# Adjacency casts moved to GpSimd, score terms reordered, and the fourth layer's row in column pieces: a four-layer graph network on one core

## The chip, the cores and the metric

One core of a Trainium2 chip runs the kernel. TensorE (PE) does matmuls and transposes, VectorE (DVE), ScalarE (ACT) and GpSimd (POOL) do elementwise work, SyncE (SP) and ACT issue the DMAs. The metric is the device time of one execution in microseconds; the median over runs of the same program is quoted.

## The reference

A dense graph of N = 1354 nodes with 64 features and an int32 adjacency matrix, and four layers, each followed by a residual sum and a layer norm:

```python
x = ln(x + L0(x))   # attention, one score per edge; neigh = x[adj] takes row 0 or row 1 only
x = ln(x + L1(x))   # (adj == 1) @ x + x
x = ln(x + L2(x))   # 8 heads: e = S1[i,k] + S2[j,k], k = adj[i,j]; softmax(leaky(e)) @ V; @ Pw + Pb
x = ln(x + L3(x))   # e = s_i + t_j, leaky, masked by adj > 0, softmax @ (x W), elu
```

As adj holds 0 and 1, L0's edge score depends only on whether adj is 1 (all other terms are masked), that is on row 1 of x as the neighbour and on the node itself: one score per node, weighted into a masked sum.

## The kernel before

The nodes are cut into T = 11 tiles of 128 (the last has 74 rows). Everything is ordered by hand: each engine has one list of instructions and semaphores join them, so an instruction that waits holds all that stands behind it on its engine.

**Front (L0).** SP loads x, then the 11 adjacency tiles (128 x 1354 int32, 677 KB each) into a ring of five buffers, STAGE; tile t >= 5 waits until tile t - 5 has been cast (an_ready). ACT casts each tile to bf16 (`cast`, L440) into AN. PE transposes it in 11 blocks (`adj_transposed`, L1074) into PSUM (PSTR, two buffers). The blocks are copied out to AT, column blocks 0 to 7 by DVE (L735; for tiles 8, 9 and 10 by ACT, L447) and blocks 8 to 10 by ACT (L448). PE then sums the features with tile it as rows (`sums0`, L1092, 11 matmuls). PE's order is transpose of tile it, wait for the copies of tile it - 1, sums of it - 1. The hidden layer of L0 is computed beside it, transposed (HID is 64 x 1408, L456), and its scores are 11 small matmuls (L1067) between the sums. DVE finishes each of three groups of tiles (0 to 3, 4 to 7, 8 to 10): sums (`attention_sums`), residual, norm statistics; POOL does the power -0.5 (`rstd`, L333); DVE scales to X[1]. X[1] is split into three bf16 parts for an exact product: groups 0 and 2 on DVE (`thirds`), group 1 by ACT and POOL in turns.

**L1.** `sums1` (L1099) multiplies AT with the three parts, four or three source tiles for all 11 output tiles at a time, so the output of every tile is finished only in the last of three rounds. Between the rounds PE transposes weights (`wts_mm`). ACT writes eight patterns LHS1 (L469).

**Middle (set-up of L2).** PE transposes X[2], folds weights, and makes the score terms AB (`ab`, L1176). ACT copies AB out of PSUM twice, as f32 (AB, L515) and as bf16 (TERMS rows 0 to 31, L516); the rest R1 is taken (chunk 0 on POOL, L386 to L388; chunks 1 and 2 on DVE, L799 to L802) and is split again. `row_of_first` (L1190) makes head 0's row, ACT copies it to ROW0 (L528), POOL adds B0 to get Z tile 0 (`z0`, L342) and then the other tiles (L359).

**Eight heads.** For each tile DVE picks by the adjacency (`pick`, L883, COPY_PREDICATED of the PE result `u1`, L1237, into Z), ACT and DVE apply leaky and exp, PE weighs (L1250). The change touches nothing here.

**L3 (end).** PE transposes X[3] by groups, `scores3` (L1354) makes the scores, DVE and PE find the maxima (L956 to L963, L1381, L1384), and `f_row` (L1360) spreads the target scores over the partitions, 512 columns and two halves at a time. ACT takes the exponential of the first 1024 columns (R3, L621) when two of three rows are there, and DVE's weights (L967) and PE's sums (L1405) follow. `idle_work` (L1045) is a matmul on zeros that nobody reads.

## Time and profile before

| what | us |
|---|---|
| median of 3 runs | 305.93 (303.12 to 306.2) |
| the profiled execution, its own time | 304.52 |
| its span, first to last instruction | 302.3 |
| first layer, until its last sums | 34.8 |
| second layer, until its last sums | 47.1 |
| first pick of head 0 | 61.2 |
| exponential R3 of the fourth layer starts | 274.6 |

The times in the last four lines are from the start of the span. 2.2 us of the profiled execution lie outside the span. In the rows below, a timeline row has the start, the duration from first start to last end, engine, line, operation, tiles, shapes, count, and in brackets the idle time before it with its releaser.

### The profile page before, as it was taken

The page shows a single profiled execution, that of the slowest core. Times are in us where ns is not written, and L with a number is a line of the kernel's source. Part 1 is how long each engine was busy: PE and PEld are TensorE (multiplying, and loading weights), DVE is VectorE, ACT ScalarE, POOL GpSimd, SP SyncE. Part 2 cuts the span into 40 slices and gives each one's busy share as a digit, 9 for nine tenths or more (in the row PEclk, how much of TensorE's full clock was granted, in tenths as well). Part 3 has the DMA queues.
Part 4 walks back from the last instruction along what each step waited for, and adds up shares of the span by engine and source line. Part 5 has one row for each costly group of instructions (what it writes and reads, how often), then busy time and mean ns, then how long its engine had stood idle before and what let it go on. Part 6 is the DMA issues. An engine that isn't in the chain of part 4 may idle for free.

```text
span 302.3 us, 5167 instructions
## 1 busy us (share of the span) xinstructions
PE 276.9 (92%) x2105; PEld 171.9 (57%) x2105; DVE 259.0 (86%) x324; ACT 251.4 (83%) x176; POOL 200.4 (66%) x152
## 2 busy tenths in 40 slices
PE   8899899988969999899899999999999999999980
PEld 3598897554635665555565565466466465553360
DVE  3338838699999999999999999999999996656995
ACT  3879888769969999999999999999999999127620
POOL 8601224599996499789969969969969922122804
PEclk9999999999999999999999999999999999996997
DMA  6997000030200200200200110020000000000002
GB/s 179 392 403 137 3 1 2 8 101 0 94 0 0 92 2 0 94 1 2 91 1 2 55 39 0 11 82 0 2 0 2 0 1 2 0 2 1 0 0 46
DMA packets 7530, 13.98 MB, mean 46 GB/s; under 512 B 5007, under 2 KB 5055, under 8 KB 7508
## 3 DMA queue, kind: packets, MB, share of 16 engines
q1 hardware_dynamic: 7122, 13.64, 13.7%
q8 instruction: 16, 0.26, 0.4%
q10 hardware_dynamic: 386, 0.03, 0.1%
q14 instruction: 6, 0.05, 0.1%
HBM read 13.21 MB, written 0.39 MB: 45 GB/s over the span
## 4 chain that ended last, share of the span: by engine, by line
PE 29%; POOL 28%; DVE 26%; issue 10%; ACT 3%; DMA 2%; SPq 1%; DVEq 0%; POOLq 0%
DVE Z L883 18%; POOL Z L359 16%; POOL Y L367 11%; PE PS L1250 6%; PE PS L1099 3%; PE PS L1405 3%; PE PS L1276 3%; DMA Z<-in_adj_dram 2%; PE PS L1092 2%; DVE BACK L903 2%; DVE Z L967 2%; PE PS L1045 2%; PE PS L1074 1%; PE PS L1237 1%; POOL STAT L333 1%
## 5 line engine op out<-in xcount | busy, mean ns | idle before, releaser
L883 DVE COPY_PREDICATED Z<-AT,PS 128x1354 f32<-128x1354 uint16 x88 | 142.9, 1701 | 1.2
L1250 PE MATMUL PS<-Z,XG 128*64 128x384 f32 (+3 forms) x704 | 132.5, 463 | 0.7 <-ACT Z L563 0.6
L359 POOL TENSOR_SCALAR Z<-ROW,B 128x1354 f32<-128x1354 f32 x87 | 124.0, 1439 | 7.6 <-PE PS L1250 7.2
L1237 PE MATMUL PS<-TERMS,LHS 128*64 128x512 bf16 (+1 forms) x528 | 83.7, 357 | 9.0 <-DVE Z L883 8.5
L1250 PEld LDWEIGHTS PS<-Z,XG 128*64 128x64 f32 (+1 forms) x704 | 63.1, 136 | 34.5 <-issue 20.9
L563 ACT ACTIVATE Z<-Z,NEGC 128x2708 f32<-128x2708 f32 (+1 forms) x34 | 81.0, 2412 | 0.3
L548 ACT ACTIVATE Z<-Z 128x2708 f32<-128x2708 f32 (+1 forms) x32 | 77.2, 2414 | 0.3 <-DVE Z L883 0.3
L1237 PEld LDWEIGHTS PS<-TERMS,LHS 128*64 128x64 bf16 x528 | 37.7, 109 | 45.4 <-DVE Z L883 22.3
L367 POOL TENSOR_TENSOR Y<-Y,BACK 128x704 f32<-128x704 f32 x7 | 36.5, 5217 | 19.5 <-DVE BACK L903 19.5
L333 POOL TENSOR_TENSOR STAT<-STAT 128x4 f32<-128x4 f32 (+2 forms) x11 | 12.0, 1087 | 51.2 <-DVE STAT L699 42.4
L892 DVE SCALAR_TENSOR_TENSOR Z<-Z 128x4062 f32<-128x4062 f32 (+1 forms) x10 | 39.9, 4006 | 0.0
L558 ACT ACTIVATE Z<-Z,NEGC 128x4062 f32<-128x4062 f32 (+1 forms) x10 | 29.8, 2995 | 2.9 <-DVE Z L892 2.9
L1045 PE MATMUL PS<-WARM 128*128 128x512 bf16 (+1 forms) x101 | 22.0, 351 | 1.2 <-DVE WARM L714 1.2
L421 POOL TENSOR_TENSOR Z<-Z,AT 128x1024 f32<-128x1024 f32 (+1 forms) x5 | 8.0, 1609 | 11.1 <-ACT Z L631 10.8
L440 ACT ACTIVATE Z<-Z 128x1354 bf16<-128x1354 int32 (+1 forms) x11 | 14.6, 1327 | 0.9 <-DMA Z<-in_adj_dram 0.8
L967 DVE SCALAR_TENSOR_TENSOR Z<-PS,S,AT 128x330 f32<-128x330 f32 (+1 forms) x17 | 13.8, 892 | 1.7 <-ACT PS L621 1.7
L1045 PEld LDWEIGHTS PS<-WARM 128*128 128x128 bf16 x101 | 8.4, 105 | 10.5 <-issue 5.7
L1092 PE MATMUL PS<-XS,AT 128*128 128x193 bf16 x121 | 12.2, 248 | 2.3 <-ACT AT L448 1.0
L1405 PE MATMUL PS<-Z,XG 128*64 128x512 f32 (+3 forms) x88 | 14.1, 470 | 0.1
L1276 PE MATMUL PS<-PROJ,NUM 128*128 128x130 f32 x84 | 11.0, 281 | 2.4 <-DVE Z L883 2.4
L1276 PEld LDWEIGHTS PS<-PROJ,NUM 128*128 128x128 f32 x84 | 9.9, 190 | 5.0 <-issue 5.0
L1092 PEld LDWEIGHTS PS<-XS,AT 128*128 128x128 bf16 x121 | 9.8, 98 | 3.4 <-issue 2.2
(188 smaller groups left out, 254.2 us busy)
## 6 DMA issues: line engine op xcount, KB each, us to landing
Z<-in_adj_dram SPq DMA_DIRECT2D x10, 677.0 KB, 7.5
ROW<-a_rows_dram SPq DMA_DIRECT2D x7, 677.0 KB, 3.9
Z<-in_adj_dram SPq DMA_DIRECT2D x1, 338.5 KB
X<-in_x_dram SPq DMA_DIRECT2D x1, 320.0 KB
out_dram<-Y SPq DMA_DIRECT2D x1, 256.0 KB
ROW<-in_L_gnn_Qw_dram SPq DMA_DIRECT2D x1, 128.0 KB
ROW<-in_L_gnn_Kw_dram SPq DMA_DIRECT2D x1, 128.0 KB
ROW<-in_L_gnn_Vw_dram SPq DMA_DIRECT2D x1, 128.0 KB
```

The lines of the kernel that those rows point to most:

```text
L359: nc.gpsimd.tensor_scalar(Z[:, t, 0:N], ROW0[h % 2][:, :], 1.0, B0[:, t, h:h + 1], ALU.mult, ALU.add).then_inc(z0_ready, 1)
L367: nc.gpsimd.tensor_tensor(Y[:, :, :], Y[:, :, :], BACK[:, 0:T, 0:D], ALU.add).then_inc(num_added, 1)
L548: nc.scalar.activation(Z[:, lo:hi, 0:N], Z[:, lo:hi, 0:N], ACT.Prelu, alpha=0.2).then_inc(leaky_act, 1)
L558: nc.scalar.activation(Z[:, a:b, 0:N], Z[:, a:b, 0:N], ACT.Exp, bias=NEGC[:, h:h + 1]).then_inc(p_ready, 1)
L563: nc.scalar.activation(Z[:, a:b, 0:N], Z[:, a:b, 0:N], ACT.Exp, bias=NEGC[:, h:h + 1]).then_inc(p_ready, 1)
L883: nc.vector.copy_predicated(Z[:, t, 0:N], AT[:, t, 0:N].bitcast(U16), U[g % 2]).then_inc(z_ready, 1)
L892: nc.vector.scalar_tensor_tensor(Z[:, a:b, 0:N], Z[:, a:b, 0:N], 0.2, Z[:, a:b, 0:N], ALU.mult, ALU.max).then_inc(leaky_dve, 1)
L1045: mm(PS[:, bank, lo:hi], WARM[:, 0:P], WARM[:, 0:hi - lo], start=True, stop=True)
L1092: ins = mm(PSN0[:, it % SLOTS, 0:W0], AT[:, j, it * P:(it + 1) * P], XS[0][:, j, :], start=j == 0, stop=j == T - 1)
L1237: ins = mm(U[g % 2][half * D:half * D + D, c:c + w], LHS1[:, h, t * P + half * D:t * P + half * D + D], TERMS[:, c:c + w], start=True, sto ...
L1250: ins = mm(out_ap, XG[0:k, t, :], lower(t, 6 * n + part, 6 * n + part + 2 * tiles - 1), start=first, stop=last)
L1276: ins = mm(back_banks(h)[:, b // 3, b % 3 * 2 * W2:(b % 3 + 1) * 2 * W2], NUM2[:, b * P:(b + 1) * P], PROJ[:, h, :], start=True, stop=True)
```

## The change

- **x** is loaded in three parts (10 x 128 rows, 64 rows, 10 rows) and the last adjacency tile in two: 64 rows as before, and the last 16 rows of the matrix into partitions 58 to 73 of a spare area (LHS1, heads 6 and 7), issued ahead of tile 9. The weight loads wait until tile 9 has landed.
- **Casts**: tiles 0, 1 and 9 stay on ACT; tiles 2 to 8 and 10, and the 10 last rows by themselves, are cast on POOL, in order, each waited for. ACT takes all 11 blocks of the copies of tiles 4 to 7, 9 and 10; DVE has blocks 0 to 7 of tiles 0 to 3 and 8.
- **Hidden layer**: it is made with nodes on partitions (HID is 128 x 11 x 64); the score is a product and a reduction on DVE, and the 11 score matmuls go. The neighbour's part is added to the bias row of FC1.
- **Splits of X[1]**: groups 0 and 1 by ACT and POOL in turns, group 2 on DVE. PE starts the second layer after the split of group 0; its last rounds are reordered so that tiles 0 to 3 are finished first.
- **Middle**: the transpose of X[2] group 0 stands ahead of the weight folds. ACT copies the bf16 term first; R1 of chunks 1 and 2 is taken by DVE out of PSUM; chunk 1's second split is on POOL. The last chunk of Z tile 0 is made by ACT out of PSUM (`first_z`). Idle matmuls stand between the `b0` and row steps. Two constants of POOL (1.22 and 0.29 us) are made later.
- **End**: the row of the fourth layer is made in pieces of 256 columns, set between the other steps in place of some idle matmuls.

```diff
+WHOLE = LAST // 16 * 16
+BOTH_ON_ACT = (4, 5, 6, 7, 9, 10)
+CAST_ON_POOL = (2, 3, 4, 5, 6, 7, 8, 10)
@@ SP @@
+            sp.dma_start(X[0][0:WHOLE, T - 1, :], x[(T - 1) * P:(T - 1) * P + WHOLE, :]).then_inc(x_in, 16)
+            sp.dma_start(X[0][WHOLE:LAST, T - 1, :], x[(T - 1) * P + WHOLE:N, :]).then_inc(x_in, 16)
             for t in range(T):
                 if t >= STAGES:
-                    sp.wait_ge(an_ready, t - STAGES + 1)
+                    wait_cast(sp, t - STAGES)
+                if t == T - 2:
+                    sp.dma_start(LAST_ROWS[LAST - 16:LAST, :], adj[N - 16:N, :]).then_inc(tail_in, 16)
+                rows = WHOLE if t == T - 1 else P
+                sp.dma_start(STAGE[0:rows, t % STAGES, :], adj[t * P:t * P + rows, :]).then_inc(adj_in[t], 16)
+            sp.wait_ge(adj_in[T - 2], 16)
@@ POOL @@
+            def cast(t):
+                pool.wait_ge(adj_in[t], 16)
+                rows = WHOLE if t == T - 1 else P
+                alone(nc.gpsimd.tensor_copy(AN[0:rows, t, 0:N], STAGE[0:rows, t % STAGES, :]), an_pool)
+            def group_rest(n):
+                lo, hi = GROUPS[n]
+                pool.wait_ge(mid_hi, n + 1)
+                nc.gpsimd.tensor_tensor(RES[:, lo:hi, :], X[1][:, lo:hi, :], XS[1][:, lo:hi, 0:D], ALU.subtract).then_inc(mid_rest, 1)
+                pool.wait_ge(mid_mid, n + 1)
+                alone(nc.gpsimd.tensor_tensor(XS[1][:, lo:hi, 2 * D:3 * D], RES[:, lo:hi, :], XS[1][:, lo:hi, D:2 * D], ALU.subtract), mid_split)
+            for t in range(2, 9):
+                cast(t)
+            pool.wait_ge(tail_in, 16)
+            alone(nc.gpsimd.tensor_copy(AN[WHOLE:LAST, T - 1, 0:N], LAST_ROWS[WHOLE:LAST, :]), an_tail)
+            cast(10)
             rstd(0, *GROUPS[0])
+            group_rest(0)
             rstd(1, *GROUPS[1])
+            group_rest(1)
             rstd(2, *GROUPS[2])
@@ ACT @@
             cast(0)
             cast(1)
+            block_copied(0, False)
             act.wait_ge(hid_mm, 1)
+            nc.scalar.activation(HID[:, :, :], OWN, ACT.Prelu, alpha=0.01).then_inc(hid_read, 1)
+            block_copied(1, False)
+            pattern(0)
+            block_copied(2, False)
+            pattern(1)
+            nc.scalar.activation(WROW[:, :], SC[:, 2, :], ACT.Exp).then_inc(score_exp, 1)
+            block_copied(3, False)
+            for t in range(4, 8):
+                block_copied(t, True)
+            cast(9)
+            block_copied(8, False)
+            block_copied(9, True)
+            block_copied(10, True)
+            group_hi(0)
+            group_mid(0)
+            pattern(2)
+            pattern(3)
+            group_hi(1)
+            group_mid(1)
@@ DVE @@
             block_copied(0)
             block_copied(1)
+            weighted()
             block_copied(2)
+            scores()
             block_copied(3)
             attention_sums(0)
             residual_sums(0)
             cen0 = variances(0)
+            block_copied(8)
             attention_sums(1)
+            dve.wait_ge(chain, cen0)
+            scaled(X[1], *GROUPS[0]).then_inc(x_ready, 1)
@@ PE, second layer @@
-            pe.wait_ge(x_ready, 1)
+            pe.wait_ge(mid_split, 1)
             sums1(range(0, T), 0, 4)
...
+            sums1(range(0, 6), 4, 8)
+            sums1(range(0, 4), 8, T)
+            sums1(range(6, 8), 4, 8)
+            sums1(range(4, 8), 8, T)
+            sums1(range(8, T), 4, 8)
+            sums1(range(8, T), 8, T)
@@ PE, middle @@
             ab(1)
             ab(2)
+            idle_work(7, 2)
             b0(0)
+            idle_work(7, 2)
+            b0(1)
+            idle_work(7, 2)
             row_of_first(0)
             b0(2)
+            idle_work(7, 2)
             row_of_first(1)
             row_of_first(2)
@@ PE, end @@
             scores3(0)
+            f_part(0, 0, 256)
+            idle_work(1, 1)
             x_transposed(1, X[3], 1)
             idle_work(1, 1)
             x_transposed(1, X[3], 2)
+            idle_work(1, 2)
             scores3(1)
             scores3(2)
+            f_part(0, 256, 512)
             pe.wait_ge(max3_ready, 1)
             tr(PS[0:2, 6, 0:P], MX3[:, 0:2], IDF[:, :]).then_inc(max3_mm, 1)
+            idle_work(4, 1)
+            f_part(1, 0, 256)
             pe.wait_ge(max3_ready, 2)
             mm(PS[:, 6, P:P + 2], ONES[0:2, :], DG3[:, :], start=True, stop=True).then_inc(max3_mm, 1)
+            f_part(1, 256, 512)
+            idle_work(4, 2)
+            f_part(2, 0, 512)
```

## Rows read from the trace of the kernel before

**Rows 1.** The page: span and busy time of each engine.
```profile
span 302.3 us, 5167 instructions
PE 276.9 (92%) x2105; PEld 171.9 (57%) x2105; DVE 259.0 (86%) x324; ACT 251.4 (83%) x176; POOL 200.4 (66%) x152
```
**Rows 2.** A stretch: length, busy (count) by engine, clock, DMA share, GB/s.
```profile
13.10:34.80 21.70, 20.24 (x245) 18.61 (x246) 13.43 (x46) 19.12 (x25) 1.81 (x2) 1.00 0.71 228
```
**Rows 3.** A stretch of 2 us in the front, the same columns.
```profile
16.00:18.00 2.00, 2.00 (x27) 1.90 (x26) 0.29 (x1) 1.67 (x3) 0.00 (x0) 1.00 1.02 422
```
**Rows 4.** The chain that ended last, front: start, length, what.
```profile
2.70 7.21 DMA Z<-in_adj_dram
...
11.18 1.41 ACT HID L456
...
15.03 0.98 PE PS L1067 x8
```
**Rows 5.** Timeline of ACT in the front.
```profile
23.49 1.32 ACT L440 ACTIVATE Z<-Z 128x1354 bf16<-128x1354 int32 x1
...
30.90 1.01 ACT L447 ACTIVATE AT<-PS 128x1024 bf16<-128x1024 bf16 x1
31.81 0.49 ACT L448 ACTIVATE AT<-PS 128x384 bf16<-128x384 bf16 x1
```
**Rows 6.** Timeline of PE in the first and second layer.
```profile
31.06 0.79 PE L1074 MATMUL PS<-IDB,Z 128*128 128x128 bf16 x11
...
33.68 1.10 PE L1092 MATMUL PS<-XS,AT 128*128 128x193 bf16 x11 [0.19 <-issue]
34.62 3.86 PE L1099 MATMUL PS<-XS,AT 128*128 128x192 bf16 x44
...
46.83 0.24 PE L1102 MATMUL PS<-XS,TWICE 128*128 128x192 bf16 x1
```
**Rows 7.** POOL's groups by shape: count | busy us, mean ns | idle before.
```profile
L386 POOL TENSOR_TENSOR Z<-Z,TERMS 32x512 f32<-32x512 f32 x1 | 1.1, 1149 | 0.5 <-ACT TERMS L516 0.5
...
L393 POOL COPY XG<-X 128x693 f32<-128x693 f32 x1 | 0.8, 757 | 0.0
...
L387 POOL CAST Z<-Z 32x512 bf16<-32x512 f32 x1 | 0.6, 602 | 0.1
```
**Rows 8.** Timeline of DVE in head 0.
```profile
79.29 7.75 DVE L892 SCALAR_TENSOR_TENSOR Z<-Z 128x4062 f32<-128x4062 f32 x1
```
**Rows 9.** Timeline of POOL in the same time.
```profile
77.26 5.54 POOL L359 TENSOR_SCALAR Z<-ROW,B 128x1354 f32<-128x1354 f32 x4
83.39 4.91 POOL L359 TENSOR_SCALAR Z<-ROW,B 128x1354 f32<-128x1354 f32 x1 [0.59 <-PE PS L1250]
```
**Rows 10.** Timeline of DVE, finishing group 0 and reading the second layer.
```profile
24.33 0.41 DVE L753 TENSOR_TENSOR NRM<-NRM,STAT 128x256 f32<-128x256 f32 x1
...
44.78 0.96 DVE L841 TENSOR_REDUCE CEN<-PS 128x256 f32<-128x768 f32 x1 [2.94 <-PE PS L1102]
```
**Rows 11.** Timeline of POOL, its last constant and the split of group 1.
```profile
12.51 0.29 POOL L328 COPY PICK<-SEL 128x128 bf16<-128x128 bf16 x1
...
37.11 0.66 POOL L373 TENSOR_TENSOR RES<-X,XS 128x256 f32<-128x256 f32 x1 [1.97 <-ACT XS L476]
```
**Rows 12.** The chain that ended last, middle and end of the kernel.
```profile
50.38 0.97 PE PS L1176 x2
...
60.58 0.55 POOL Z L342
...
270.13 1.01 PE PS L1360 x4
...
272.68 1.93 PE PS L1360 x4
```
**Rows 13.** A stretch of PE near the end: length, busy (count), granted clock.
```profile
272.00:273.00 1.00, 1.00 (x5) 0.50 0.00 0
```

More of the change, by code:

```diff
@@ L233, in graph_kernel, with wait_cast @@
         elu_in, elu_exp, out_done = sem("elu_in"), sem("elu_exp"), sem("out_done")
+        def wait_cast(engine, t):
+            on_pool = sum(u <= t for u in CAST_ON_POOL)
+            if t in CAST_ON_POOL:
+                engine.wait_ge(an_pool, on_pool)
+            else:
+                engine.wait_ge(an_ready, t + 1 - on_pool)
         block = ctx.enter_context(nc.Block())
@@ L263, in _ @@
                 sp.wait_ge(lo_first, 1)
-                for s, (ready, count) in enumerate(((hi_ready, chunks), (mid_ready, chunks), (lo_ready, chunks - 1))):
+                for s, (ready, count) in enumerate(((hi_ready, chunks), (mid_ready, chunks), (lo_first, chunks - 1))):
                     if count > 0:
                         sp.wait_ge(ready, count)
+                    if part == 1 and s == 2:
+                        sp.wait_ge(lo_ready, 1)
                     sp.dma_start(LHS1[96 + s:97 + s, :, lo:hi], TERMS[32 * s + 3 * H:32 * s + 4 * H, lo:hi]).then_inc(b1_in[part], 16)
-            sp.wait_ge(hi_ready, len(CHUNKS))
+            sp.wait_ge(ab_sb, len(CHUNKS))
             sp.dma_start(a0_rows[:, :], AB[0:H, :]).then_inc(a0_out, 16)
@@ L454, in _ @@
             act.wait_ge(hid_mm, 1)
-            act.wait_ge(near_sb, 1)
-            nc.scalar.activation(HID[:, :], OWN, ACT.Prelu, bias=NEAR[:, 0:1], alpha=0.01).then_inc(hid_read, 1)
-            block_copied(0, False)
-            for t in range(2, T):
-                cast(t)
-                block_copied(t - 1, t - 1 in BOTH_ON_ACT)
-                if t == 5:
-                    act.wait_ge(score_dif, 1)
-                    nc.scalar.activation(WROW[:, :], SC[:, 2, :], ACT.Exp).then_inc(score_exp, 1)
@@ new lines, in _, with group_hi, group_mid @@
+            cast(9)
+            block_copied(8, False)
+            def group_hi(n):
+                lo, hi = GROUPS[n]
+                act.wait_ge(x_ready, n + 1)
+                nc.scalar.activation(XS[1][:, lo:hi, 0:D], X[1][:, lo:hi, :], ACT.Copy).then_inc(mid_hi, 1)
+            def group_mid(n):
+                lo, hi = GROUPS[n]
+                act.wait_ge(mid_rest, n + 1)
+                nc.scalar.activation(XS[1][:, lo:hi, D:2 * D], RES[:, lo:hi, :], ACT.Copy).then_inc(mid_mid, 1)
@@ L483, in _, with fold_copies @@
             nc.scalar.activation(WT[:, :], PS[0:D, 1, 384:384 + D], ACT.Copy).then_inc(wts_sb, 1)
-            for h in range(2, H):
+            for h in range(4, H):
                 pattern(h)
-            act.wait_ge(fold_mm, 1)
-            nc.scalar.activation(W32[:, :], PS[0:W2, 0, 320:320 + 4 * H], ACT.Copy)
-            nc.scalar.activation(SW[:, 0:1], PS[0:D, 0, 361:362], ACT.Copy)
-            nc.scalar.activation(SW[:, 2:3], PS[0:D, 0, 361:362], ACT.Copy, scale=-1.0)
-            nc.scalar.activation(SW[:, 1:2], PS[0:D, 0, 360:361], ACT.Copy).then_inc(fold_sb, 1)
+            def fold_copies():
+                act.wait_ge(fold_mm, 1)
+                nc.scalar.activation(W32[:, :], PS[0:W2, 0, 320:320 + 4 * H], ACT.Copy)
+                nc.scalar.activation(SW[:, 0:1], PS[0:D, 0, 361:362], ACT.Copy)
+                nc.scalar.activation(SW[:, 2:3], PS[0:D, 0, 361:362], ACT.Copy, scale=-1.0)
+                nc.scalar.activation(SW[:, 1:2], PS[0:D, 0, 360:361], ACT.Copy).then_inc(fold_sb, 1)
             def v_copy():
@@ L1198, in projections @@
                 ins.then_inc(proj_mm, 1)
+            pe.wait_ge(wts_sb, 1)
             x_transposed(0, X[2], 0)
+            for half in range(2):
+                for c in range(4):
+                    mm(PS[0:W2, 0, 320 + half * 2 * H:320 + (half + 1) * 2 * H], QKT[:, 4 * half + c, :],
+                       AW[:, :, half, c, :], start=c == 0, stop=c == 3)
+            mm(PS[0:D, 0, 360:362], WT[:, :], A3[:, :], start=True, stop=True)
+            pe.wait_ge(fold3_set, 2)
+            mm(PS[:, 0, 384:384 + D], FOLD3[:, :], W3S[:, :], start=True, stop=True).then_inc(fold_mm, 1)
             v_folded()
@@ L1355, in scores3, with f_part @@
                 ins.then_inc(st_mm, 1)
-            def f_half(n, half):
+            def f_part(n, lo, hi):
                 c, w = CHUNKS[n]
-                ins = mm(PSflat[half * D:half * D + D, c:c + w], FREP[:, half * D:half * D + D], XT[0:D, c:c + w], start=True, stop=True)
-                if half == 1:
+                for half in range(2):
+                    ins = mm(PSflat[half * D:half * D + D, c + lo:c + min(hi, w)], FREP[:, half * D:half * D + D],
+                             XT[0:D, c + lo:c + min(hi, w)], start=True, stop=True)
+                if hi >= w:
                     ins.then_inc(f_mm, 1)
-            def f_row(n):
-                f_half(n, 0)
-                f_half(n, 1)
             pe.wait_ge(f_rows, 1)
```

211 lines of the change are left out of this document (99 added, 112 removed).

## The prediction

> **What bounds the kernel now.** I read the page first: no engine is busy all the time, DVE 86%, ACT 83%, POOL 66% [rows 1]. So I went by stages. From 61.2 us on, the eight heads run in a fixed pattern that the change doesn't touch; whatever is saved ahead of the first pick moves them earlier by the same amount. Three places are changed: the front and second layer (to 47.1), the middle (to 61.2), the row of the fourth layer (270 to 274.6).
>
> In the front the last sums end at 34.78 [rows 6]. PE is busy 20.24 of 21.7 us, but ACT 19.12 too [rows 2]: ACT casts every tile (1.32) and copies blocks, 0.49 a tile or 1.01 + 0.49 where it has both [rows 5]. The chain of waits goes through the first tile's DMA, the hidden layer on ACT (1.41), and the score matmuls of PE (0.98 for four of them) [rows 4]. PE's need without scores is 0.61 + 1.05 = 1.66 us a tile (0.79 and 1.10 with the modelled end of the last matmul) [rows 6]. The DMA moves 0.42 MB per us at full share in the front [rows 3], 1.65 us for a tile of 0.693 MB. So there are three paces close together: DMA 1.65, PE 1.66, ACT 1.32 + 0.49 to 2.8. Before, ACT and the scores set the end, and the data is there earlier: with tile 1 landed at 9.91 [rows 4], tile 8 can be there at 9.91 + 7 x 1.65 = 21.5, tile 9 at 23.1 and tile 10 at 24.2 (adding its 0.40 MB of halves and tail).
>
> **A. First layer.** ACT loses eight casts (10.6 us), gets five of the 1.01 copies in place of three, and is no bound. POOL gets ten casts, counting the 10-row one, which is as long along its rows as a whole one. POOL's cast of int32 isn't in the trace. Nearest rows: 512 elements f32 to bf16 in 0.602, 693 f32 copied in 0.757 [rows 7]; that is 0.155 / 181 = 0.86 ns an element, 0.602 + 842 x 0.86 = 1.33 us for 1354. The bound above is POOL's two-input operation, 1.149 for 512 [rows 7], scaled by length 3.0 us. I take 1.35 (one input, one output, as the cast row), plus 0.1 for the wait on its own semaphore: 1.45, under the DMA's 1.65. POOL is free at 11.2 (its constants end at 12.8 now [rows 11], less the 1.5 moved), and from 13.1 on it had only two operations in this layer [rows 2]. So casts follow the landings: tile 8 cast at 21.5 + 1.45 = 23.0, the ten rows at 24.4, tile 10 at 25.9.
>
> Now what the casts share with DVE. In head 0 a DVE operation with two SBUF inputs, issued at 79.29, lasted 7.75 us, to 87.04; POOL had run back to back to 77.26 + 5.54 = 82.80, and 87.04 - 82.80 is 4.24; POOL's next one, started at 83.39, took 4.91 instead of 1.38 and ended 1.26 after DVE did [rows 8, 9]. The two exclude each other for whole instructions, and the one behind waits through all that is queued in front. In the front POOL idles today; after the change it casts in 85% of the time in which DVE finishes group 0. Four of those DVE operations have two SBUF inputs (the scale factor, the product L753 of 0.41 [rows 10], the residual sum, the centring). Each waits for the cast that is running, never more than one, since POOL's waits leave a gap between casts: about 1.0 on average, and gives POOL 0.4 of delay. DVE's chain for group 0 starts at 18.3, when the sums of tile 3 are done, and takes 4.0 of work + 4 x 1.0 = 8.0: 26.3. Behind it on DVE stands the copy of tile 8's blocks (0.69), and PE's sums of tile 8 wait for that: they end at 28.1. POOL's last cast slips by 4 x 0.4 to 27.5; transposes 0.8, both copies on ACT 1.5, sums 1.1 follow: 30.9. The first layer ends 3.9 us earlier (34.8 to 30.9). Were the exclusion free, it would end at 29.3, 5.5 earlier; that is the bound on the good side.
>
> The Trainium skill has the same exclusion as a rule (SBUF — State Buffer, Who interferes with whom): a VectorE instruction with two SBUF inputs and a GpSimd instruction that reads SBUF need the same ports, and the second to issue is blocked until the first is done. By that rule the four operations wait as taken here, and the copies out of PSUM do not; the trace agrees in the 4.91 of rows 9.
>
> Small terms at nothing: the x loads (the adjacency lands after them), the hidden layer's 22 passes (about as long as the 2.6 of now, ahead of the second cast at 11.3), product and reduction of the score on DVE (1.7 us, while DVE waits 2 to 3 us per tile for PE), 0.5 us of constants. If the cover were gone, the 1.7 of DVE would come on.
>
> **B. Second layer.** Now its first round starts at once, since DVE split group 0 long before. After the change the split of group 0 stands on ACT behind the copies of tile 10 (29.8) and on POOL behind all casts (27.5) and the power (1.08): two casts of 0.42 on ACT, a difference of 0.66 on POOL [rows 11] and a second one like it, and the hand-overs: 2.4 us, so PE starts at 32.2 rather than 34.7. One round of 44 matmuls is 3.7, the weight transposes 1.2: 37.1. Group 1's split ends at 36.3 (two patterns of 1.3, then the same turns), so it is in time. POOL's power for group 2 stands behind it: 37.2, DVE's scale and four steps 1.9: 39.1, as PE ends its 24 matmuls at 39.1. The other 64 take 5.4: 44.5, against 47.1 (the end of rows 6). 2.6 us of the 3.9 are left. Tiles 0 to 3 are done at 40.6, not 44.7 [rows 10], so their norm (3.7 us) is done at 44.4, just as PE is free.
>
> **C. Middle.** Taken from the end of the sums. Transpose ahead of the folds, no idle matmul: `ab(0)` starts 2.97 behind instead of 50.38 - 47.08 = 3.30 [rows 12]. Then `ab(2)` ends 4.45 later as now (7.4), four pairs of idle matmuls at 0.43, `b0` 0.85 + 0.80 + 0.57, rows 0.22 each: row 1 is there at 11.8. ACT copies it in 0.6, POOL adds in 0.65: 13.05. The third chunk, now 0.55 on POOL behind the copy [rows 12], is on ACT out of PSUM at 12.9. First pick at 13.1 instead of 14.14: 1.0 saved. The rests of chunk 1 (POOL 1.9, done 1.4 before its row is asked for) and SP's three TERMS copies (issued from POOL's chunk 0, 51.5 - 2.6 + 4.0, some 0.3 from being late) are covered; if not, 0.5 is lost.
>
> **D. Fourth layer.** Today row 0 (1.01) stands between the scores and the transpose of the maxima, though the maxima are ready after 0.5, and row 1 (1.93) runs after them, at clock 0.50, half of full 2.4 GHz, [rows 12, 13]. PE had been busy with many short matmuls before the fall. Pieces take half of row 0 and half of row 1 off this path: 0.4 and 1.0 us, and 0.3 is given back where the half row 1 runs at half clock past the maxima. R3 starts 1.1 earlier. If the clock stays at 1.00 there it is 2.3; if it falls earlier, 0.5.
>
> **Sum.** 2.6 + 1.0 + 1.1 = 4.7. Span 302.3 - 4.7 = 297.6. The profiled execution took 304.52, 2.2 outside its span, and the median of the runs is 305.93, 1.4 above it. I predict the median at 305.9 - 4.7 = 301.2.
>
> **Rivals.**
> 1. POOL is the bound: a cast of about 2.0 us, between the two bounds. Tile 8's is done at 11.7 + 7 x 2.1 = 26.4, the ten rows at 28.5, tile 10's at 30.6; split of group 0 at 35.2. Nothing is left of the front; C and D leave 1.7: 304.2. For it: nobody has shown int32 here. Against it: the cast row and the copy row lie on one line. The Trainium skill (GPSIMD Engine Reference, Elementwise — side-by-side cycle accounting) has a best case of 1.8 cycles an element for a tight loop, 2.0 us for 1354 at 1.2 GHz; by that the time would be the 304.2 of this rival, and rows 7 show less for the casts there are. Chance 0.13.
> 2. It ends slower: POOL's casts at the price of its two-input operation, 3.0 us [rows 7]. Tile 10's cast is done at 11.7 + 9 x 3.1 = 39.6, the split of group 0 at 44.2 against a start at 34.7: 9.5 lost, 2.1 regained, 313. Each 0.1 on a cast costs 0.9; the sign turns at 2.2 us. Chance 0.06.
> 3. Also slower, another place: DVE is starved by POOL, as in rows 8, where it waited through three instructions and 3.5 us. With 3.5 for each of four operations the copy of tile 8's blocks comes at 36, the first layer ends at 39: 3 + 1.3 lost, 2.1 regained, 308. It decides from 1.9 us a wait. Against it: POOL's z0 don't wait for anything there, the casts do. Chance 0.07.
> 4. The change is neutral at most places: the front's gain is used up by the new hand-over on ACT and POOL and by late weight loads (they start after 23 us; the last must land by 36), C and D lose to their covers; 1.5 us are left, 304.4. Chance 0.12.
>
> My forecast has 0.62. Its own range is 298.5 to 303. The whole range, with the good bound (5.5 instead of 3.9 in A, 2.3 in D, some 2.7 more) and rivals 1 and 4: 298.5 to 305.3. About 1% (3.1 us) is what a measurement of this kernel can tell. Faster by over 1%, below 302.9: the forecast and a little of 1 and 4, 0.68; within: 0.19; slower: 2 and 3, 0.13.
>
> **What would show it.** POOL's cast at 1.3 to 1.45 us (A right; at 2 rival 1, at 3 rival 2); DVE's operations of group 0 lengthened to about 1.4 each (near 0.4: A's good bound; over 3: rival 3); last sums of the first layer at 31, first round of the second at 32.2, its last matmul at 44.5; first pick at 57.6; R3 at 269.9, with the clock beside it; the two steps of row 0 and row 1 [rows 12] shorter. I am wrong if the cast is slow, or if ACT or POOL has the split of group 0 later than 34.

## The result, and the profile after

Over 19 executions of each, the changed kernel takes 302.65 us in the median and the kernel before 305.72. The medians differ by 3.1 us; the ratio, taken over the least disturbed executions of both, is 0.988 (95% interval 0.985 to 0.991), or 3.7 us. One program's executions differ by some 6 us (299.6 to 305.7 for the changed one), so medians over all executions are compared below, with a 95% interval of their difference from resampling in brackets where it decides something, and single profiles serve to find places. For the change itself that is 3.1 us (1.4 to 4.5). The profiled execution took 299.94 us.

The page of the changed kernel, which answers to [rows 1]:

```profile
span 298.2 us, 5187 instructions
PE 272.8 (91%) x2107; PEld 171.1 (57%) x2107; DVE 256.3 (86%) x317; ACT 245.5 (82%) x175; POOL 215.5 (72%) x165
```

The span is 4.1 us shorter; 15 us of work have moved onto POOL and 6 us off ACT. Where the 4.1 us came from is best seen by marks that both kernels have (us from the span's start; the last sums' end is start plus length of the last matmul):

| mark | before | after | gained so far |
|---|---|---|---|
| first layer's last sums end | 34.78 | 32.30 | 2.5 |
| second layer's first round starts | 34.62 | 33.44 | 1.2 |
| second layer's last matmul ends | 47.08 | 46.22 | 0.9 |
| first pick | 61.22 | 59.71 | 1.5 |
| third pick | 64.83 | 64.13 | 0.7 |
| long DVE operation of head 0 ends | 87.04 | 84.42 | 2.6 |
| last scaled sums of the heads | 247.12 | 244.50 | 2.6 |
| R3 is read | 274.63 | 270.56 | 4.1 |

The timeline of POOL in the front of the changed kernel (start, length, engine, line, operation, out<-in, count, idle before and what ended it):

```profile
16.03 1.32 POOL L344 CAST Z<-Z 128x1354 bf16<-128x1354 int32 x1 [0.35 <-DMA Z<-in_adj_dram]
17.69 1.32 POOL L344 CAST Z<-Z 128x1354 bf16<-128x1354 int32 x1 [0.34 <-DMA Z<-in_adj_dram]
21.46 1.32 POOL L344 CAST Z<-Z 128x1354 bf16<-128x1354 int32 x1 [2.46 <-DMA Z<-in_adj_dram]
23.76 1.32 POOL L344 CAST Z<-Z 128x1354 bf16<-128x1354 int32 x1 [0.98 <-DMA Z<-in_adj_dram]
25.14 1.31 POOL L402 CAST Z<-LHS 10x1354 bf16<-10x1354 int32 x1
26.85 1.31 POOL L344 CAST Z<-Z 64x1354 bf16<-64x1354 int32 x1 [0.40 <-DMA Z<-in_adj_dram]
28.24 1.05 POOL L349 TENSOR_TENSOR STAT<-STAT 128x4 f32<-128x4 f32 x1
31.55 0.65 POOL L395 TENSOR_TENSOR RES<-X,XS 128x256 f32<-128x256 f32 x1 [2.26 <-ACT XS L515]
32.73 0.66 POOL L397 TENSOR_TENSOR XS<-RES,XS 128x256 bf16<-128x256 f32 x1 [0.53 <-ACT XS L521]
```

The cast costs 1.31 us, against 1.35 taken. Up to tile 6 (17.69) casts follow each other at the DMA's 1.66 us a tile; then POOL waits 2.46 us for tile 7 and 0.98 for tile 8. After the casts it still has the power (L349) and, behind two turns with ACT, the split of group 0.

The timeline of PE around the hand-over, which answers to [rows 6]:

```profile
29.64 1.10 PE L1174 MATMUL PS<-XS,AT 128*128 128x193 bf16 x11
31.20 1.10 PE L1174 MATMUL PS<-XS,AT 128*128 128x193 bf16 x11 [0.45 <-issue]
33.44 3.87 PE L1181 MATMUL PS<-XS,AT 128*128 128x192 bf16 x44 [1.15 <-POOL XS L397]
...
45.97 0.24 PE L1184 MATMUL PS<-XS,TWICE 128*128 128x192 bf16 x1
```

PE now idles 1.15 us between the layers, where it went straight on before.

The stretches of the front in the changed kernel (length, busy and count by engine, clock, DMA share, GB/s), which answer to [rows 3]:

```profile
16.00:20.00 4.00, 4.00 (x57) 3.87 (x56) 2.15 (x6) 3.07 (x6) 2.63 (x2) 1.00 1.03 410
20.00:22.00 2.00, 1.53 (x21) 1.26 (x18) 1.86 (x11) 1.69 (x3) 0.54 (x1) 1.00 1.01 268
22.00:24.00 2.00, 1.17 (x18) 1.17 (x19) 1.12 (x2) 0.34 (x1) 1.02 (x2) 1.00 0.95 249
```

The DMA engines are as busy as ever from 20 us on (share 1.01 and 0.95), but move 268 and 249 GB/s instead of 410.

The long DVE operation of head 0, its successor, and POOL beside it, in the changed kernel, which answer to [rows 8, 9]:

```profile
78.63 5.79 DVE L976 SCALAR_TENSOR_TENSOR Z<-Z 128x4062 f32<-128x4062 f32 x1
84.34 1.68 DVE L967 COPY_PREDICATED Z<-AT,PS 128x1354 f32<-128x1354 uint16 x1
```
```profile
74.33 1.70 POOL L436 TENSOR_TENSOR Y<-X,PBB 128x704 f32<-128x704 f32 x1
76.01 11.05 POOL L381 TENSOR_SCALAR Z<-ROW,B 128x1354 f32<-128x1354 f32 x5
```

5.79 us instead of 7.75, with the same work: it waited less for POOL. That alone is 1.96 of the 4.1 us, and nothing in the change touches it.

### The profile page after: what moved, and what is told of

Read it like the earlier page. It is cut to its first block, busy times and chain, and to the rows that moved or that the text cites. A ratio compares the mean times of both kernels' runs of the same rounds, so it can differ in the third digit from the quotient of the medians.

```text
span 298.2 us, 5187 instructions
## 1 busy us (share of the span) xinstructions
PE 272.8 (91%) x2107; PEld 171.1 (57%) x2107; DVE 256.3 (86%) x317; ACT 245.5 (82%) x175; POOL 215.5 (72%) x165
## 4 chain that ended last, share of the span: by engine, by line
PE 28%; POOL 27%; DVE 25%; issue 8%; DMA 6%; ACT 3%; SPq 1%; DVEq 0%; POOLq 0%
DVE Z L967 18%; POOL Z L381 14%; POOL Y L389 9%; PE PS L1330 9%; DMA Z<-in_adj_dram 6%; PE PS L1356 4%; PE PS L1489 3%; PE PS L1317 2%; PE PS L1129 2%; DVE Z L1051 2%; DVE BACK L987 2%; PE PS L1181 2%; POOL STAT L349 1%; PE PS L1437 1%; PE PS L1239 1%
## 5 line engine op out<-in xcount | busy, mean ns | idle before, releaser
L1317 PE MATMUL PS<-TERMS,LHS 128*64 128x512 bf16 (+1 forms) x528 | 84.9, 362 | 7.3 <-DVE Z L967 6.3
L389 POOL TENSOR_TENSOR Y<-Y,BACK 128x704 f32<-128x704 f32 x7 | 36.5, 5217 | 19.5 <-DVE BACK L987 19.5
L976 DVE SCALAR_TENSOR_TENSOR Z<-Z 128x4062 f32<-128x4062 f32 (+1 forms) x10 | 37.9, 3810 | 0.0
L349 POOL TENSOR_TENSOR STAT<-STAT 128x4 f32<-128x4 f32 (+2 forms) x11 | 11.9, 1079 | 26.3 <-DVE STAT L771 22.2
L1129 PE MATMUL PS<-WARM 128*128 128x512 bf16 (+1 forms) x99 | 21.1, 343 | 1.2 <-DVE WARM L786 1.2
L344 POOL CAST Z<-Z 128x1354 bf16<-128x1354 int32 (+1 forms) x8 | 10.5, 1314 | 5.1 <-DMA Z<-in_adj_dram 5.1
L1129 PEld LDWEIGHTS PS<-WARM 128*128 128x128 bf16 x99 | 8.1, 107 | 10.2 <-issue 6.6
L1181 PE MATMUL PS<-XS,AT 128*128 128x192 bf16 x121 | 11.5, 246 | 1.3 <-POOL XS L397 1.1
```

The lines of the kernel that those rows point to most:

```text
L389: nc.gpsimd.tensor_tensor(Y[:, :, :], Y[:, :, :], BACK[:, 0:T, 0:D], ALU.add).then_inc(num_added, 1)
L976: nc.vector.scalar_tensor_tensor(Z[:, a:b, 0:N], Z[:, a:b, 0:N], 0.2, Z[:, a:b, 0:N], ALU.mult, ALU.max).then_inc(leaky_dve, 1)
L1129: mm(PS[:, bank, lo:hi], WARM[:, 0:P], WARM[:, 0:hi - lo], start=True, stop=True)
L1317: ins = mm(U[g % 2][half * D:half * D + D, c:c + w], LHS1[:, h, t * P + half * D:t * P + half * D + D], TERMS[:, c:c + w], start=True, sto ...
```

## The experiments

All medians are over all executions of the kernel in the row. The kernel before was run again beside each series and stands at 305.5 to 305.7 in every one; the changed kernel was run in the first series only. "Return" is the end of the long DVE operation in head 0, "tail" the stretch from the last scaled sums to the reading of R3. The times are from each kernel's one profile, the medians from 4 to 19 executions. The clock falls listed are those ahead of the last scaled sums and in the tail (start, length); each is a stretch at 0.50.

| kernel | median us (executions) | layer 2 ends | long DVE op | return | tail | clock falls |
|---|---|---|---|---|---|---|
| before | 305.72 (19) | 47.08 | 7.75 | 87.04 | 27.51 | 271.2, 6.8 |
| changed | 302.65 (19) | 46.22 | 5.79 | 84.42 | 26.06 | 62.7, 3.4 |
| act_casts | 306.31 (10) | 50.74 | 5.74 | 88.92 | 26.06 | 67.2, 3.4 |
| half_loads | 301.77 (4) | 44.15 | 7.76 | 83.71 | 27.48 | 267.9, 6.8 |
| no_last_rows | 302.70 (10) | 44.61 | 7.53 | 84.79 | 27.19 | 55.9, 3.4; 86.6, 3.4; 270.9, 10.2 |
| early_rows | 300.45 (6) | 46.30 | 5.11 | 84.86 | 26.06 | 49.6, 3.4 |
| handover | 302.73 (12) | 47.87 | 4.45 | 84.67 | 27.19 | 26.9, 3.4; 64.4, 3.4; 269.2, 10.2 |
| before_gap | 302.72 (12) | 46.83 | 5.08 | 84.14 | 27.70 | 268.1, 10.2 |
| after_gap | 300.18 (6) | 45.61 | 5.30 | 84.08 | 26.37 | 61.5, 6.8; 269.7, 6.8 |
| warm_gap | 304.42 (12) | 45.80 | 5.39 | 84.55 | 27.48 | 57.1, 3.4; 268.8, 6.8 |
| tail_only | 306.13 (6) | 47.63 | 5.54 | 88.09 | 26.60 | 58.4, 6.8; 273.4, 6.8 |
| front_only | 302.87 (12) | 47.42 | 7.77 | 88.63 | 27.53 | 13.4, 3.4; 51.0, 3.4; 272.8, 6.8 |
| gap_old_end | 299.00 (6) | 46.14 | 5.15 | 83.11 | 26.33 | none |
| end_filled | 301.76 (12) | 45.68 | 4.86 | 83.19 | 27.89 | 56.9, 3.4; 268.6, 10.2 |

### The front: what the casts are worth, and what bounds it now

**act_casts** puts the casts of tiles 2 to 8 back on ACT, each ahead of the copies of the tile before it (a part of the edit):

```
-CAST_ON_POOL = (2, 3, 4, 5, 6, 7, 8, 10)
+CAST_ON_POOL = (10,)
...
             for t in range(4, 8):
+                cast(t + 1)
                 block_copied(t, True)
```

> The changed kernel with the casts of tiles 2 to 8 back on ScalarE, each ahead of the copies of the tile before it; the last tile's casts stay on GpSimd. Theory: ScalarE then has 10 casts of 1.32 and six copies of 1.01 beside the 0.49 ones in the front, 1.32 + 1.01 + 0.49 = 2.8 us a tile from tile 4 on, and is the bound: the last sums of the first layer end 4 to 6 us later than 32.3, ratio to before about 1.005. Rival: the landings of the adjacency bound the front whoever casts; then they end at 33 to 34, ratio 0.993.

ACT against POOL in the first layer, act_casts (same columns as the stretches above; its layer ends at 36.83):

```profile
13.00:34.80 21.80, 16.57 (x206) 14.15 (x206) 11.95 (x34) 21.15 (x27) 3.67 (x3) 1.00 0.60 201
```

ACT is busy 21.15 of 21.80 us and PE 16.57: ACT is the bound. The first layer ends 4.5 us later than in the changed kernel, the second layer's last matmul too (50.74 against 46.22), and the median is 3.7 us higher (2.0 to 6.9). So without the moved casts nothing of the front's gain is left: with the larger share of the block copies and the casts both on ACT, the second layer ends 3.7 us later than in the kernel before, and the median is 306.3 against 305.7. That the moved casts are enough by themselves is not shown: no run has them without the new way to the scores, which took the 11 score matmuls off PE.

**half_loads** moves half of each tile's bytes and casts that half twice, so it works on another matrix (a part of the edit):

```
-STAGE[0:rows, t % STAGES, :], adj[t * P:t * P + rows, :]
+STAGE[0:rows, t % STAGES, 0:HALF], adj[t * P:t * P + rows, half_at(t):half_at(t) + HALF]
```

> The changed kernel with half the columns of each adjacency tile loaded and read twice by the casts (every cast is as long as it was; the matrix is another one, so the rest of the computation works on other numbers). Theory: from tile 7 on the front waits for landings (2.46, 0.98, 0.86 and 0.40 us in the profile); with half the bytes those waits go, GpSimd's own pace of 1.31 + 0.1 us a tile or TensorE's 1.55 is left, and the last sums end at 28 to 29.5 instead of 32.3. Rival: the exclusion of GpSimd and VectorE, or ScalarE's copies, bound it, then no more than 1 us is gained.

The second layer ends 2.07 us earlier, at 44.15. When the data is there, what was predicted for the second layer (44.5) is met, with the exclusion of DVE and POOL in place. So 2 us of the late end of the front are a matter of landings. The expectation asked for more: the first layer ends at 30.26, not at 28 to 29.5, and PE is busy 16.42 of the 17.30 us before that, which points to PE as the next bound. The median, over four executions, is 0.9 us below the changed kernel's (from 6.1 below to 1.7 above), which tells nothing.

**no_last_rows** leaves the ten last rows' transfer and cast out; **early_rows** keeps them, but issues the transfer ahead of tile 4 and casts ahead of tile 7, where POOL idled (it also has the wait in head 1 described below; the edit of the transfer):

```
-                if t == T - 2:
+                if t == 4:
                     sp.dma_start(LAST_ROWS[LAST - 16:LAST, :], adj[N - 16:N, :]).then_inc(tail_in, 16)
```

> The changed kernel without the load of the matrix's last 16 rows and without their cast on GpSimd (rows 64 to 73 of the last tile keep the ones that were set before). Theory: GpSimd's 1.31 for ten rows lies in its waits for landings, but the load of 16 rows goes to few partitions and delays tiles 9 and 10; the last sums end at most 0.5 us earlier. Rival: the ten-row cast sets the end of the front; then they end 1.3 us earlier.

> The changed kernel with the wait of POOL in head 1, and the transfer of the last ten rows issued ahead of tile 4 instead of tile 9, with POOL's conversion of them ahead of tile 7's, where it stands idle 2.46 us for that tile's last packets. Nothing is left out. Theory 1 (the ten rows' conversion of 1.31 us stands in the chain of POOL's last conversions): without those rows altogether the second layer's sums ended at 44.6 against 46.2, so here they end at 44.8 to 45.2 and the median is 1 to 1.5 us below that of the run with the wait alone. Theory 2 (the late packets bound the chain, whatever POOL does before): 46 us again, and no gain.

Without the rows the second layer ends at 44.61, 1.6 us earlier, though the median stays (302.70 against 302.65, from 3.2 below to 2.0 above); with the rows early it ends at 46.30, no earlier at all. POOL's casts in early_rows:

```profile
20.99 1.38 POOL L404 CAST Z<-LHS 10x1354 bf16<-10x1354 int32 x1
22.43 2.97 POOL L344 CAST Z<-Z 128x1354 bf16<-128x1354 int32 x2
26.26 1.31 POOL L344 CAST Z<-Z 64x1354 bf16<-64x1354 int32 x1 [0.85 <-DMA Z<-in_adj_dram]
```

The ten rows are out of the way, POOL still waits 0.85 us for the last half tile, and neither sets the end. The end hangs on tile 9, the one late tile whose cast stayed on ACT. The chain of the changed kernel that ended last, around it (start, length, what):

```profile
16.08 9.82 DMA Z<-in_adj_dram
...
25.92 1.34 ACT Z L476
27.31 0.79 PE PS L1156 x11
28.10 0.94 PE PS L1174 x11
29.04 0.63 PE PS L1156 x11
29.69 1.02 ACT AT L487
```

ACT casts tile 9 the moment that it has landed, PE waits 0.45 us for this cast and transposes, does the sums of tile 8, and transposes tile 10 without a wait: POOL has had tile 10 ready since 28.16, ahead of its turn at 28.88. The trace has the marks that each transfer leaves on its semaphore (16 to a tile; the tile is usable at the 16th), and they agree:

| kernel | tile 7, 15th mark | tile 7, 16th | tile 9, 16th | tile 10, 16th | layer 2 ends | after tile 9 | after tile 10 |
|---|---|---|---|---|---|---|---|
| changed | 19.11 | 21.34 | 25.90 | 26.73 | 46.22 | 20.3 | 19.5 |
| after_gap | 19.09 | 20.38 | 25.29 | 26.11 | 45.61 | 20.3 | 19.5 |
| gap_old_end | 18.65 | 20.02 | 25.85 | 26.55 | 46.14 | 20.3 | 19.6 |
| no_last_rows | 19.65 | 20.22 | 24.28 | 25.14 | 44.61 | 20.3 | 19.5 |
| early_rows | 19.62 | 21.14 | 25.32 | 26.14 | 46.30 | 21.0 | 20.2 |
| half_loads | 15.30 | 15.45 | 20.44 | 20.69 | 44.15 | 23.7 | 23.5 |

In four kernels the second layer ends 20.3 us after the last mark of tile 9, wherever that falls. In early_rows 0.7 more go by: POOL's cast of tile 7 now stands behind that of the ten rows, PE waits 1.17 us for it, ACT's copies of tile 7 come later, and ACT, behind them, begins tile 9's cast only at 26.00. So the ten rows' new place saved nothing and cost 0.7. The 1.6 us of no_last_rows are a landing of tile 9 that much earlier; the 85 KB left out are 0.2 us of it at 410 GB/s, and changed and after_gap, with the same loads, differ by 0.6 themselves.

Two things make the landings late. The rate falls, as seen above. And from tile 7 on (in early_rows from tile 6) the 16th mark is late: in the changed kernel by 2.2 us for tiles 7 and 8, 1.8 for tile 9 and 1.0 for tile 10. An instruction fetch of 16384 bytes goes through one DMA engine at about that time (at 17.31 in the changed kernel, lasting 1.07 us; 16.65 in early_rows). That the fetch causes it is not shown: it explains one microsecond and not two, the trace doesn't tell which of the 16 it shared, and with fetches of about the same length the 16th mark of tile 7 is only 0.6 us late in no_last_rows and 0.2 in half_loads.

**handover** gives DVE the whole split of group 0 (as in the kernel before), ahead of the copy of tile 8's blocks, and POOL the power ahead of tile 8's cast:

```
             for t in range(2, 8):
                 cast(t)
+            rstd(0, *GROUPS[0])
+            cast(8)
...
             cen0 = variances(0)
+            input1(0, cen0)
             block_copied(8)
```

> The changed kernel, but GpSimd's power for group 0 stands ahead of its cast of tile 8, and VectorE splits group 0 in its idle time ahead of tile 8's blocks, as the kernel before did. Theory: the second layer's first round no longer waits for the casts and for ScalarE's copies of tile 10, and starts 1.1 us earlier (33.4 to 32.3), and the whole kernel gains 0.7 to 1.1 us against the changed one, ratio to before 0.985. Rival: group 1's split sets the second layer's end anyway; then the first round starts earlier and the last sums still end at 46.2, ratio 0.988.

The median is 302.73 against 302.65: nothing (from 1.7 below to 2.2 above). The pause between the layers is gone, but it went into the first layer, whose sums end at 35.09, and the second layer ends 1.7 us later, at 47.87. The expectation and its rival, which left that end at 46.2, both missed this. DVE there:

```profile
24.90 1.55 DVE L781 TENSOR_TENSOR X<-CEN,STAT 128x256 f32<-128x256 f32 x1 [1.01 <-POOL STAT L349]
26.49 1.29 DVE L732 CAST XS<-X 128x256 bf16<-128x256 f32 x1
27.82 1.46 DVE L733 TENSOR_TENSOR RES<-X,XS 128x256 f32<-128x256 f32 x1
29.31 0.30 DVE L734 CAST XS<-RES 128x256 bf16<-128x256 f32 x1
29.64 0.43 DVE L735 TENSOR_TENSOR XS<-RES,XS 128x256 bf16<-128x256 f32 x1
```

Three operations take 1.55, 1.29 and 1.46 us while POOL casts from 24.86 to 29.00 with hardly a gap; right after, their like take 0.30 and 0.43. That is 1.0 to 1.1 us of wait each, the price that the prediction put on the exclusion. It holds for the cast L732 too, though that has one input only. PE waited 2.42 us for tile 8 in the same time, and the clock fell at 26.9. So this order does not give the hand-over's 1.15 us back: here the split lies beside POOL's casts. Other orders were not tried.

### Head 0: the wait of DVE for POOL

**before_gap** and **after_gap** add one thing to the old and the new kernel: in head 1 POOL waits, after each of its first eight `z0`, until that is written.

```
+                if h == 1 and t < 8:
+                    pool.wait_ge(z0_ready, h * T + t + 1)
```

> The kernel before, with GpSimd waiting for its own result after each of the first eight tiles of head 1, which leaves a gap of some 0.1 us between them. Theory: VectorE's first leaky (7.75 us, 4.24 of it work) waits for GpSimd's run of instructions without a gap, and takes the shared ports at the first gap: it takes at most 5.7 us, and the time falls by 1.5 to 2.0 us, ratio 0.994. Rival: the two share the ports in some other way, or GpSimd wins each gap; then it still takes 7 to 8 us and the gaps add up to 0.8 us that nobody waits for, ratio 1.000.

> The changed kernel, with one thing more: in head 1, POOL waits for each of its first eight z0 tiles to be written before it goes on, so that the first long DVE leaky of head 0 finds a moment in which POOL holds nothing. Theory 1 (the front's gain and the gain of this wait are two things that add): before with the same wait stood at 302.7 against 305.6, so the changed kernel goes from 302.7 to about 300, and in the profile the long DVE operation takes about 5 us and the stretch from the end of the second layer's sums to DVE's return 37 us or less, against 38.2. Theory 2 (the changed kernel already meets POOL in the better phase, 5.79 us against 7.75, so that most of its own gain is that phase): it stays within 1 us of 302.7, and above the 301.

The DVE rows of before_gap, and then of after_gap:

```profile
79.06 5.08 DVE L894 SCALAR_TENSOR_TENSOR Z<-Z 128x4062 f32<-128x4062 f32 x1
```
```profile
78.78 5.30 DVE L978 SCALAR_TENSOR_TENSOR Z<-Z 128x4062 f32<-128x4062 f32 x1
```

With the wait the operation takes 4.86 to 5.30 us in all five kernels that have it; without, 4.45 to 7.77 in the other nine, with no relation to what was changed. The old kernel goes from 305.5 to 302.7 (2.8 us, 1.7 to 4.0, about as much as the change itself brings), and its one profile agrees: DVE returns 2.9 us earlier, 84.14 against 87.04. The two sets of times overlap (300.9 to 303.9 with the wait, 300.1 to 307.8 without), and the best time is no better: what goes is the long half. That fits a wait whose length is a matter of phase.

The new kernel goes from 302.65 to 300.18 (2.5 us, 0.1 to 5.2, over six executions). Its profiles don't show this gain, as the one without the wait had met POOL well already (5.79 against 5.30; DVE returns 0.3 us earlier). With POOL's pauses the operation is 0.6 to 1.1 us longer than the 4.24 of its work, so DVE gets in at the next pause; in [rows 8] it waited 3.5. As both kernels gain, the change's own worth is not this wait: with the wait on both sides it is 302.72 to 300.18, 2.5 us (0.1 to 4.6). But in the one pair of profiles [rows 8] it makes up half of the difference.

### The end and the clock

**tail_only** is the old kernel with the new end, **front_only** the new one with the old end, **gap_old_end** the latter with POOL's wait, to be compared with after_gap. The edit is the same in all three: the fourth layer's rows in two column halves and the order of the steps around them.

> The kernel before, with only the fourth layer's row cut into column pieces. Theory: the end of the change is worth 1.4 us by itself (in the traces the exponential R3 starts 27.86 us after the last exchange of the heads before, 26.43 after it in the changed kernel), so the ratio to before is 0.995, and TensorE's granted clock stays at 1.00 around the maxima. Rival: the piecing costs as much as it saves and the 1.4 us came only from the clock, which happened to fall in one profile; then the ratio is 1.000 and the clock falls to 0.50 here too.

> The changed kernel with the row of the fourth layer made whole, as before. Theory: what is left is the front and the middle (1.5 us at the first pick) and the wait of VectorE's first leaky in head 0 (7.75 us before, 5.79 after): together 2.6 us, ratio 0.991. Rival: the wait in head 0 was an accident of one profile; then only 0.7 to 1.5 us are left, ratio 0.995 to 0.998, and that instruction takes 7 to 8 us in the profile.

> The same with the fourth layer's rows and the order of the steps around them as before, so that only the end differs from the run beside it. Theory 1 (the new end is worth 1.45 us, but only in executions in which TensorE's clock has not fallen before the rows are read): the stretch from the last scaled sums to the reading of the rows is 27.5 us with the clock falling some 24 us into it, and over many executions the median is 0.3 to 1.2 us above that of the new end. Theory 2 (the new end's extra work ahead of the maxima gives back all it gains): the two medians are within 0.3 us.

The new end on the old kernel: 306.13 against 305.5 (from 0.2 below to 1.8 above). The old end on the new one: 302.87 against 302.65; with the wait, 299.00 (all six between 298.1 and 299.5) against 300.18 (298.0 to 302.8). In three pairs the new end never gains, though its profile showed 1.45 us; none of the three differences is clear of the spread. front_only gained 2.6 us on the kernel before, as expected, though its long operation took 7.77 us, as its rival had it.

The tails in the table sort themselves by one thing only, whether and when the clock falls before R3: old end 26.33 without a fall, 27.51 to 27.70 with one; new end 26.06 (three times) without, 27.19 to 27.48 with an early one, 26.37 and 26.60 with a fall within the last 1.4 us. Like with like, the pieces are worth 0.27 us where the clock holds, and next to nothing where it falls 24.1 us after the last scaled sums (27.48 against 27.51). The page's difference of 1.45 was that the clock happened to hold. The stretches of gap_old_end, then of after_gap, in the same place:

```profile
266.00:270.00 4.00, 3.70 (x20) 1.31 (x20) 2.25 (x8) 1.05 (x4) 0.00 (x0) 1.00 0.01 4
270.00:274.00 4.00, 2.82 (x14) 0.72 (x12) 3.24 (x3) 3.94 (x5) 1.00 (x1) 1.00 0.01 2
```
```profile
266.00:270.00 4.00, 3.77 (x29) 2.47 (x30) 1.27 (x7) 0.33 (x3) 0.00 (x0) 0.97 0.02 4
270.00:274.00 4.00, 4.00 (x14) 0.86 (x10) 3.20 (x4) 3.69 (x6) 0.00 (x0) 0.50 0.01 2
```

PE's busy share before is about the same (3.70 and 3.77 of 4.00); one stays at 2.4 GHz, one goes to 1.2. Two runs tried to hold the clock with dummy work: **end_filled** adds a matmul of 512 columns after the first and the second group of scores, **warm_gap** three in the pause of the middle.

```
             scores3(0)
+            idle_work(1, 1)
```
```
             u1(0, 0)
+            pe.wait_ge(row_sb, 1)
+            idle_work(6, 3)
```

> The changed kernel with the wait of POOL in head 1, and two matmuls of 512 columns on dummy data more, one after the first and one after the second group of the fourth layer's score matmuls (three columns each), which stand 1.7 us long before the place where the granted clock falls in four of six profiles of the new end. Theory 1 (the clock falls because of the thin stretch): it stays at 1.00 from 258 us to the reading of the rows, that stretch takes 26.06 us plus at most 0.4 instead of 27.5, and the median is 0.5 us or more below the run beside it. Theory 2 (the fall comes from somewhere else, and whether it comes is a matter of phase): the clock falls again some 24 us after the last scaled sums, and the median is 0.2 to 0.4 us above.

> The changed kernel with three idle matmuls in the 0.7 us in which TensorE waits for the rows between its first two tiles of head 0. Theory: the granted clock fell to 0.50 from 62.8 to 66 because of this pause, and the first third tile was picked 0.7 us late; with the pause filled the clock stays at 1.00 and 0.5 to 0.7 us are gained, ratio 0.986. Rival: the clock does not fall in most executions, or falls all the same; then the ratio stays 0.988.

Neither showed that it can. In end_filled the clock falls at 268.6 all the same, and the median is 1.6 us above after_gap (from 1.2 below to 3.7 above). In the profile of warm_gap the clock fell at 57.1, 2.7 us ahead of the dummy work (59.77), with PE busy without a gap before:

```profile
54.00:57.00 3.00, 3.00 (x26) 2.59 (x26) 2.90 (x7) 2.00 (x4) 1.87 (x3) 1.00 0.02 5
57.00:60.00 3.00, 3.00 (x13) 0.86 (x13) 1.45 (x6) 1.86 (x5) 1.67 (x3) 0.52 0.18 31
```

So this profile doesn't test what the filled pause does; it shows that a pause isn't needed for a fall. The three dummy matmuls ran mostly at half clock, 1.19 us long, ahead of the second tile's. The median is 304.42, 1.8 us above the changed kernel's (from 0.7 below to 3.6 above). What decides whether the clock falls stays open. What can be read off is that a fall between 49 and 68 us stands in 9 of the 11 profiles with the new front and in one of the three with the old one (tail_only). From the second layer's end to DVE's return, with POOL's wait in place, gap_old_end takes 36.97 us without a fall, before_gap 37.31 without one, end_filled 37.51, after_gap 38.47 and early_rows 38.56 with one: the new middle gains 0.3 with the clock held and loses up to 1.2 with a fall.

gap_old_end beats both kernels: 299.00 us, a ratio of 0.983 (0.979 to 0.987) to the kernel before. It is the change's front and middle, the old end, and the wait. Against before_gap, which has the same end and the same wait, the front and the middle bring 3.7 us by medians (2.5 to 4.5), the best resolved worth of them here. The two profiles are 3.4 us apart, but only 1.0 of it is there when DVE returns (83.11 against 84.14). Then nothing until the last scaled sums, 1.4 in the tail and 1.0 behind R3, where the two run the same code and the clock fell at 268.1 for 10.2 us in before_gap alone. Whether the new front makes such falls rarer, or one profile had luck, is open.

## Why the prediction came near

The forecast was 301.2, the median is 302.65; inside the forecast's own range of 298.5 to 303, and below the times of all four rivals, though rival 4 (gains used up by the hand-over and by covers, 304.4) describes the end rightly and lies hardly further off. The nearness is in part luck. The sum had 2.6 + 1.0 + 1.1 = 4.7; the marks show 0.9, 0.65 less what the clock takes back, and 0 to 0.3, together 1.9 at most. And 2 us of the profile's gain come from a place that the sum didn't have.

- **A, the cast.** Right: 1.31 us against 1.35, from the line through the cast and the copy of rows 7. Two counts were off, without weight in the sum: POOL has nine casts, not ten, and ACT six of the 1.01 copies, not five. By the estimate of 2.0 us from the Trainium skill's 1.8 cycles an element (GPSIMD Engine Reference, Elementwise — side-by-side cycle accounting) rival 1 would have held; the trace disagrees.
- **A, the exclusion.** The mechanism was right and the price per wait too (1.0 to 1.1 in handover), the number of waits wrong. I charged four waits of 1.0 to the chain of group 0 and got 8.0 us; it took 4.9. DVE in that chain, in the changed kernel:

```profile
19.73 0.42 DVE L831 TENSOR_TENSOR NRM<-NRM,STAT 128x256 f32<-128x256 f32 x1
20.19 0.42 DVE L832 TENSOR_TENSOR Y<-NRM,X 128x256 f32<-128x256 f32 x1
...
21.70 1.10 DVE L771 TENSOR_SCALAR STAT<-MOM 128x4 f32<-128x4 f32 x1
22.71 0.41 DVE L754 SCALAR_TENSOR_TENSOR CEN<-MOM,Y 128x256 f32<-128x256 f32 x1
```

The two-input operations ran in the 2.46 us in which POOL waited for tile 7 (to 21.46), and the one that waited, by 0.9 us, for the cast that began then is L771, with one input. I had POOL at 85% and so left its pauses out, and I counted two-input operations alone. Nor did POOL's casts slip by the 4 x 0.4 charged: each took 1.31 or 1.32. The Trainium skill (SBUF — State Buffer, Who interferes with whom) says that casts and `tensor_scalar` can also enter the modes in which VectorE takes both port pairs and so contends with GpSimd; L771 and handover's cast of 1.29 agree.
- **A, the landings and the path.** Here A failed. I extended 1.65 us a tile from tile 1 and got 23.1 for tile 9 and 24.2 for tile 10; their last marks came at 25.90 and 26.73. And the end was put behind POOL's cast of tile 10, where it lies behind ACT's cast of tile 9. The full DMA share of rows 3 said how busy the engines were, not that a tile is complete at that pace: of tile 9's 2.8 us, 1.8 are the 16th mark and 1.0 the slower rate. The trace of the kernel before had the warning, in the same columns as rows 3:

```profile
22.00:24.00 2.00, 2.00 (x33) 2.00 (x31) 1.90 (x6) 2.00 (x3) 0.00 (x0) 1.00 1.06 229
```

  The share is full and the rate 229 GB/s; tile 8 had its last mark there at 22.63, not at 21.5. The misses of the exclusion and of the landings lie on opposite sides and partly cancel: the first layer ends at 32.30, not 30.9. half_loads shows that the landings are the cause.
- **B.** The hand-over was right: 1.15 us from the last sums to the first round, against 1.3. The end at 46.22 instead of 44.5 is A's 1.4 and 0.3 more.
- **C.** 13.49 us from the end of the sums to the first pick against 13.1 forecast and 14.14 before: 0.65 of the 1.0. The missing 0.4 are small: `ab(2)` ends 7.5 after the sums instead of 7.4, ACT's copy of row 1 starts at 12.0 instead of 11.8, and copy and addition take 1.4 instead of 1.25. The step left out is the clock: it fell at 62.7 in the changed kernel, after PE had paused 0.71 us for ACT's copy of the row. The third pick comes 17.9 after the sums, where gap_old_end, with no fall, has 17.3, and only 0.7 us of everything was left.
- **D.** Mis-sized, and the profile flattered it. The forecast of 1.1 lies by the 1.45 of the two profiles, but the runs give 0.27 with the clock held and 0 with it fallen. I had priced the pieces as if they left the critical path; in the changed kernel the maxima come 0.4 us later, as the pieces moved ahead stand before them.
- **Not in the sum.** Rows 8 and 9 gave the price of the exclusion, but I took that wait of 3.5 us as fixed. It is a matter of phase, 1.5 us after, and taking it away is worth as much as the change.

By medians the change is worth 3.1 us, or 2.5 with POOL's wait on both sides. The marks of the profiles account for 0.7 to 1.2 at the end of the second layer, up to 0.3 in the middle and up to 0.3 at the end. Some 1 us of the difference in the medians I can't place, and 2 or more in the pair before_gap and gap_old_end, where it stands with the clock's falls: the profiles are one execution each.

## What to carry to other kernels

A tile is as late as the last of its packets: check the completion of the last tiles, not the share of the DMA, before casts or copies are moved to follow the loads, and check on which engine's cast the end then hangs. Where two engines exclude each other over SBUF, a short pause in the one that issues back to back is cheap and was worth about as much here as the whole change. And compare a new stretch with the old one only between executions in which the clock did the same there.
